# Emitting the scores of key tile kt+1 ahead of the value product of key tile kt

### Which function is being tuned?

```python
...
    q_BSHK = jnp.einsum('BSE,EHK->BSHK', x_BSE, w_q)
    k_BMHK = jnp.einsum('BSE,EHK->BSHK', x_BSE, w_k)
    v_BMHK = jnp.einsum('BSE,EHK->BSHK', x_BSE, w_v)
    logits_BSHM = jnp.einsum('BSHK,BMHK->BSHM', q_BSHK, k_BMHK) / math.sqrt(Kq)
    mask = jnp.where(qpos >= mpos, 0.0, -jnp.inf)[None, :, None, :]
    probs_BSHM = jax.nn.softmax(logits_BSHM + mask, axis=3)
    out_BSHK = jnp.einsum('BSHM,BMHK->BSHK', probs_BSHM, v_BMHK)
    return jnp.einsum('BSHK,EHK->BSE', out_BSHK, w_o)
...
    y = jnp.einsum('btri,hrij->bthrj', xr, rail_maker)
    z = jnp.einsum('bthrj,hrkj->bthrk', y, rail_up_proj)
    h = jax.nn.gelu(z.reshape(b, t, -1), approximate=False)
    out = h @ w_cproj.T
...
    x = x + _L0_attn_ref(_layernorm(x, axis=-1), L0_attn_w_q, L0_attn_w_k, L0_attn_w_v, L0_attn_w_o)
    x = x + _L0_ffn_ref(_layernorm(x, axis=-1), L0_ffn_rail_maker, L0_ffn_rail_up_proj, L0_ffn_w_cproj)
...
```

### What was edited?

The score pieces of a key tile, with their exponentials and the mask, become a function emit_scores(kt) with the same body. It is called for kt = 0 ahead of the loop and then, in iteration kt, for kt+1 before the transposes and the value product of kt. Buffers, banks, instructions and the waits of each instruction are the same; only the order in PE's, ACT's and DVE's queues differs. The order is not carried over from one head to the next.

```diff
-                    for kt in range(NKT):
+                    def emit_scores(kt):
                         q0 = kt * 128
                         nsp = -(-(S - q0) // 512)
                         for j in range(nsp):
...
                                 e_mask_kt[kt] = em.op("dve", lambda v, kt=kt: v.tensor_tensor(
                                     expS[kt % 2][:, 0:128], expS[kt % 2][:, 0:128],
                                     masktri[:], ALU.mult), waits=[e_ex], inc=True)
+
+                    emit_scores(0)
+                    for kt in range(NKT):
+                        if kt + 1 < NKT:
+                            emit_scores(kt + 1)
                         while pend_tr and pend_tr[0]["hseq"] < 2 * p_idx + hh:
                             drain_tr(pend_tr.pop(0))
                         last_ev = None
```

### What does the profiler show before the change?

The page is one execution under the profiler, slowest core; times in us unless marked ns, Lnnn a source line. Parts: engine busy times, 40 slices in busy tenths (PEclk is TensorE's granted clock), DMA queues, the critical chain, the costliest instruction groups (busy, mean ns, idle before and its releaser), DMA issues.

```text
span 5955.3 us, 56433 instructions; the slowest of 8 cores (5923.6 to 5955.3 us)
## 1 busy us (share of the span) xinstructions
PE 4102.4 (69%) x19648; PEld 1701.5 (29%) x19648; DVE 956.6 (16%) x3053; ACT 1656.9 (28%) x2816; POOL 83.1 (1%) x116
## 2 busy tenths in 40 slices
PE   3666666675876867758746666666757768678587
PEld 1333333331322322313313333333313223223133
DVE  5222222221000010010052222222210000100100
ACT  1455544524004022040014554444240040120400
POOL 0000000000000000000000000000000000000000
PEclk7666666665987978969865666666658879789699
DMA  5333333312331322314310001000124313223133
GB/s 100 40 38 38 38 42 38 38 31 79 120 114 53 119 83 89 110 57 117 113 66 11 10 10 15 10 12 8 35 75 120 114 52 119 83 88 113 53 120 113
DMA packets 166895, 399.36 MB, mean 67 GB/s; under 512 B 77216, under 2 KB 77248, under 8 KB 161376
## 3 DMA queue, kind: packets, MB, share of 16 engines
q1 hardware_dynamic: 95872, 335.58, 18.2%
q0 software_dynamic: 70752, 60.17, 8.5%
HBM read 405.41 MB, written 67.11 MB: 79 GB/s over the span
## 4 chain that ended last, share of the span: by engine, by line
PE 44%; DMA 19%; ACT 18%; DVE 9%; issue 9%; SPq 1%; DVEq 0%; ACTq 0%; POOL 0%; POOLq 0%
PE PB L945 22%; DMA wbuf<-wcpb 16%; ACT expS L651 5%; PE PA L644 5%; PE PB L673 5%; ACT hT L912 4%; ACT hT L919 3%; PE PA L410 2%; PE PA L765 2%; PE PB L604 2%; PE PA L558 2%; PE PA L486 2%; DVE avn L711 1%; DVE expS L659 1%; DVE ln L872 1%
## 5 line engine op out<-in xcount | busy, mean ns | idle before, releaser
L945 PE MATMUL PB<-hT,wbuf 128*128 128x512 bf16 x8192 | 1950.5, 398 | 479.3 <-DMA wbuf<-wcpb 451.7
L945 PEld LDWEIGHTS PB<-hT,wbuf 128*128 128x128 bf16 x8192 | 806.0, 101 | 1624.0 <-issue 825.7
L651 ACT ACTIVATE expS<-PA 128x512 bf16<-128x512 f32 (+3 forms) x1280 | 627.2, 530 | 715.1 <-PE PA L644 685.1
L644 PE MATMUL PA<-qa,ka 65*128 65x512 bf16 (+3 forms) x1280 | 590.9, 530 | 119.3 <-ACT expS L651 115.9
L835 ACT ACTIVATE stat<-PB,crow 1x512 f32<-1x512 f32 x8 | 5.4, 678 | 2165.6 <-PE PB L825 2165.6
L673 PE MATMUL PB<-vaug,expS 128*128 128x65 bf16 x4352 | 360.9, 235 | 345.3 <-DVE expS L659 259.1
L673 PEld LDWEIGHTS PB<-vaug,expS 128*128 128x128 bf16 x4352 | 267.7, 121 | 554.5 <-issue 540.3
L912 ACT ACTIVATE hT<-PB 128x512 bf16<-128x512 f32 x512 | 322.1, 1064 | 0.0
L919 ACT ACTIVATE hT<-PA 128x2048 bf16<-128x2048 f32 x128 | 297.4, 2323 | 0.1
L659 DVE TENSOR_TENSOR expS<-expS,masktri 128x128 bf16<-128x128 bf16 x512 | 114.6, 224 | 981.8 <-ACT expS L651 981.1
L895 PE MATMUL PA<-ln,rails 32*128 32x512 bf16 x512 | 78.7, 597 | 254.5 <-ACT hT L919 158.0
(11 more groups left out here) (106 smaller groups left out, 2251.2 us busy)
## 6 DMA issues: line engine op xcount, KB each, us to landing
wbuf<-wcpb SPq DMA_DIRECT2D x512, 512.0 KB, 3.6
wcpb<-wcp POOLq DMA_DIRECT2D x8, 4096.0 KB, 42.4
xbuf<-xt SPq DMA_DIRECT2D x16, 1024.0 KB, 17.2
xsp<-xbuf SPq DMA_DIRECT2D x16, 1024.0 KB, 12.1
x1A<-xsp SPq DMA_DIRECT2D x4, 2048.0 KB, 9.9
y<-outA SPq DMA_DIRECT2D x32, 256.0 KB, 2.7
y<-outB SPq DMA_DIRECT2D x32, 256.0 KB, 2.7
x1B<-xsp SPq DMA_DIRECT2D x4, 2048.0 KB, 9.6
```

Of the source, the lines that this page charges most:

```text
L644: q_t=q_t, k_t=k_t, r=rows: p.matmul(PA[:, col:col + n], k_t[r[0]:r[1], kt * 128:kt * 128 + 128], q_t[r[0]:r[1], c0:c0 + n], start=True, s ...
L651: e_ex = em.op("act", lambda a, kt=kt, c0=c0, n=n, col=col: a.activation(expS[kt % 2][:, c0 - kt * 128:c0 - kt * 128 + n], PA[:, col:col + ...
L945: e_mm = em.op("pe", lambda p, fc=fc, ec=ec, half=half: p.matmul(PBb[ec % 2][:, 0:512], wbuf[:, half * 2048 + (fc % 16) * 128: half * 2048 ...
```

### How fast was the old version?

| what | value |
|---|---|
| time, median of 2 runs | 6095.29 us (6083.11 to 6107.47) |
| the profiled execution's own time | 5957.36 us |
| its span on the slowest core | 5955.3 us (8 cores: 5923.6 to 5955.3) |
| PE busy | 4102.4 us, 69% |
| ACT busy | 1656.9 us, 28% |
| DVE busy | 956.6 us, 16% |
| exponentials L651 | 1280, mean 530 ns, 627.2 us |
| score matmuls L644 | 1280 |
| value product matmuls L673 | 4352 |
| mean granted clock, 8 cores | 0.725 to 0.733 |

### What was predicted before the run?

In attention neither PE nor ACT was taken as full; they wait for each other in turn. About 6 us per head, times 32 heads, gave 190 us off 6095: 5905 us, range 5810 to 6020.

### Faster or slower?

New time over old: 0.9608, so faster.

The kernel became faster: ratio to the kernel before 0.9608, 95% interval 0.9545 to 0.9671. The medians are 5800.33 us after (11 runs) and 6085.74 us before (10 runs); their quotient differs from the ratio because the medians hold runs in which the cores of one die had a lower clock, and the ratio does not. The profiled execution took 5732.97 us with a span of 5731.0, against 5955.3 before: 224 us less.

The account below looks back on a forecast made before the run.

Parts of the forecast that it names:

- The sum: Attention, per head: gains less the loss at the head's start, about 6 us, times 32 heads 190 us.
- Its two main terms: Per head: 6.5 to 7 us gained in tiles 8 to 15; in tiles 0 to 7, 1 gained, 1 to 2 lost.
- some latency left at the last tiles: End of tiles 8 to 15: tiles too short to cover all latency, so this half takes about 11 us.
- two banks suffice in tiles 8 to 15: Tiles 8 to 15, one or two score pieces each: two banks are enough, gain 6.5 to 7 us per head.
- the two banks only move the stall: Tiles 0 to 7: three or four pieces share two banks, so PE still stalls, at another place; gain counted as 1 us.
- the 1 us won in tiles 0 to 7: Tiles 0 to 7 of each head: gain counted as 1 us, out of 6.4 at most.
- the 1 to 2 us lost at the head's start: Start of each head: the first value product waits longer for the old head's last copy, 1 to 2 us lost.
- The reason given for the loss at the head's start: Head's start: eight exponentials instead of four, each about 0.53 us, go before the old head's last copy.
- The strongest way to end otherwise: Per head, start and two-bank stall cost 4 us in tiles 0 to 7, later half gives only 4: about 6090 us.

### Why was the prediction right in its mechanism and short in its size?

The main cause: the tensor engine (PE) took its matmuls in the order of the program, and the value product of a key tile stood directly behind that tile's scores, so PE idled through the exponential on the scalar engine (ACT) and the mask on the vector engine (DVE), 1.04 us at key tile 8. With the next tile's scores and the last tile's value product in between, most of the wait is covered: PE's wait for the mask fell from 259.1 to 84.4 us over the kernel. Key tiles 8 to 15 of a head went from 17.86 to 11.69 us (mean of 32 heads), 6.17 of the 7.13 us that a head became shorter. About 1 us of these 6.17 is no gain: the scores of tile 8 now run ahead of tile 7's value product and are counted in the earlier part. Shown by doing one part alone: with the scores ahead only in tiles 8 to 15 the mask wait was 84.7 us, the later part 11.69 us again and a head 5.21 us shorter (ratio 0.973), which is 167 of the 228 us per core; with the scores ahead only in tiles 1 to 7 the mask wait stayed at 261.3 us, the later part at 17.89, and a head was 1.79 us shorter (ratio 0.9957).

Point by point:

- The forecast was a gain of 190 us, 3.1%: from 6095 to 5905 us, with 5810 to 6020 as range. The ratio is 0.9608, a gain of 3.9%, interval 3.3% to 4.6%. Applied to 6095.29 us it gives 5856, inside the range; the median after, 5800.33 us, lies 10 us below it. The time saved lay in the attention alone, as forecast; outside it the two traces agree within 7 us.
- The sum was 6 us per head and 7.13 came. Its two main terms were off in opposite directions, so the sum is closer than its parts: tiles 8 to 15 were to give 6.5 to 7 us and are worth 5.21 when the order is changed there alone; tiles 0 to 7 with the head's start were to give about nothing (1 us won, 1 to 2 lost) and gave 1.79 when it is changed there alone.
- The forecast said that tiles 8 to 15 would go from 17.75 us to about 11, with PE setting the pace (8.99 us busy) and some latency left at the last tiles, which are too short to cover it. Measured in that head 11.40. The mechanism held, but the number is in part luck: PE is busy 7.74 of the 11.40 us, mostly because tile 8's scores have left this part, and the idle time is 3.66 us where the forecast allowed 2. The largest waits are at the last tiles, as it said, 1.42 us at tile 13 and 1.10 at tile 15. Their shortness is not all of it: the mask of tile 13 also stands behind the normalisation of a finished block in DVE's queue and starts 0.57 us after its exponential has ended.
- It said that two banks suffice in tiles 8 to 15. Right: four banks change a second head of a pair, at the same granted clock of 0.50, only from 11.76 to 11.05 us there.
- It said that in tiles 0 to 7 the two banks only move the stall, since the last score pieces of the next tile still wait for ACT. Right: PE's wait for a score bank in the earlier part of a head was 4.0 us before and 3.9 after. With four banks in the new order these tiles took 19.50 us instead of 25.03 at the same clock, and PE's wait for a bank in the whole kernel fell from 136.9 to 2.3 us. The Trainium skill's "Perfetto Trace Analysis", section "Matmuls", says that independent matmul groups should rotate through different PSUM banks so that their evacuation overlaps the next group's matmuls; these runs agree, and add that with the old order the same four banks gave 2.73 us a head and with the new one 7.04, part of that from a higher clock.
- The mis-sized terms are the 1 us won in tiles 0 to 7 and the 1 to 2 us lost at the head's start. With all tiles ahead, tile 0 loses 2.86 us and tiles 1 to 7 win 3.82, together 0.96 of gain, and that with tile 8's scores added to this part. What the forecast left out is a second wait of the value product, for its own tile's last exponentials: 59.7 us over the kernel before, 27.6 with the scores ahead only in tiles 1 to 7, which is 1.0 us less a head, and none listed with all tiles ahead.
- The reason given for the loss at the head's start was wrong: the last copy of the old head, standing behind eight exponentials instead of four. PE's waits for that copy came to 16.6 us over the kernel before and 11.5 after. With the scores ahead only from tile 4 on, tile 0 was as in the old order (4.37 us), but tile 3 took 5.44 us instead of 3.14, and the head 37.26 instead of 36.40. It is the price of filling the pipeline, paid where the order begins, and since beginning it later saved nothing, most of it is an advance that later tiles give back.
- The strongest way to end otherwise, 4 us lost in tiles 0 to 7 and only 4 won after, didn't come: those tiles won 0.96 us.
- A higher clock as cause of the gain is ruled out by the trace: the mean granted clock was 0.50 in tiles 8 to 15 in both kernels, and 0.55 before and 0.53 after in tiles 0 to 7. In the 16 second heads of a pair it was 0.50 from start to end in both kernels, and their mean fell from 44.39 to 36.97 us, by 7.42.

Open: how much of the 7.04 us that four banks bring to the new order is the clock. Between one second head of a pair each, at 0.50 throughout, it is 6.24 us (36.79 to 30.55), so by this estimate less than a microsecond in the mean is left for the clock; no run held the clock fixed.

### What carries over to other kernels?

Where an engine that takes its instructions in program order, as PE took its matmuls here, feeds another and then waits for its answer, emit the next piece's feed ahead of the use of this one's answer, and look for the gain where the pieces are few and short, for there the round trip is longest against the work. Count the buffers between the two engines at the same time: here two banks for three or four pieces a step made PE stop at the bank before it reached the work that was to cover the wait, and four banks took that stop away (three were not tried). Look also at what else stands in the answering engine's queue, as the normalisation ahead of tile 13's mask did here. The order's start in each loop cost 2 to 3 us, but most of that is given back; beginning it later saved nothing.

### What did the runs show of the hardware?

The granted clock can differ between two kernels with the same matmuls. With two banks tiles 8 to 15 ran at 0.50 in all 32 heads, in either order. With the new order and four banks they averaged 0.63, and in five of the 32 heads, all of them the first of a pair and so right behind the projections, tiles 0 to 7 ran at 1.00 throughout, in 13.82 to 15.40 us, where a head at 0.50 took 19.50. Removing waits on PE can thus come with a gain larger than the waits, but these runs do not show what raised the clock: the new order alone, which also removed idle time, ran at 0.53 and 0.50, against 0.55 and 0.50 before. Nor does a long idle stretch have to come first for it to fall: in the kernel before it went from 1.00 to 0.50 at 342.2 us, 6.6 us into a head, with no idle stretch of PE over 0.76 us in the 15 us ahead.
